# Local attention: values projected for two units at once, out projection in another PSUM bank, wait for the scores moved

## The edit

The values are projected for two units at once, in odd iterations (stage 3 instead of stage 2): three matmuls of 512 columns into the whole of bank 2 take the place of six of 256, and ScalarE evicts both units' values in one activation of 512 columns. The out projection goes to columns 256 to 383 of bank 3, where the PV output has columns 0 to 255. So the out projection waits until ScalarE has read the PV output of the same iteration, and PV of the next iteration waits for the residual. On VectorE the wait for the scores stands ahead of the reciprocal instead of behind it.

```diff
--- before.py
+++ after.py
@@ -903,8 +903,8 @@
 
         ATTN_LOADS, FFN_LOADS = 4, 10
 
-        v_ps, y_ps = banks[2][:, 0:G * DL], banks[2][:, 256:256 + T]
-        oT_ps = banks[3][:, 0:2 * T]
+        v_ps = banks[2]
+        oT_ps, y_ps = banks[3][:, 0:2 * T], banks[3][:, 2 * T:3 * T]
         qkT_ps, pT_ps = banks[4], banks[5]
         s_ps = bank_pair[:, :, 0:2 * T]
         UB = HL // G
@@ -918,7 +918,7 @@
             def load_attention(l):
 
                 if not isinstance(l, int):
-                    wait_apart(sp, L["proj"], l * UNITS)
+                    wait_apart(sp, L["proj"], l * (UNITS // 2))
                     wait_apart(sp, L["rot0"], l * UNITS)
                     wait_apart(sp, L["tab"], l)
                     wait_apart(sp, L["WO"], l * B)
@@ -949,7 +949,7 @@
             return 2 * i + (k - d) // UB
 
         def attention_tensor(pe, l, beside):
-            U, NB = l * UNITS, l * B
+            U, NB, P = l * UNITS, l * B, l * (UNITS // 2)
 
             def emit(k, i, on):
                 first = 8 * i
@@ -982,20 +982,23 @@
                     last.then_inc(L["S"], 1)
                 if on(9):
                     pe.wait_ge(L["pT"], n(9) + 1)
-                    pe.wait_ge(L["v"], n(9) + 1)
+                    pe.wait_ge(L["v"], P + 4 * i + (k - 9) // 2 + 1)
                     if reused(first, k, 9, 1):
                         pe.wait_ge(L["oT"], n(9))
+                    if on(11) and (k - 11) % UB == UB - 1:
+                        pe.wait_ge(L["res"], NB + batch_of(i, k, 11) + 1)
                     for h in range(G):
                         rows = slice(h % 2 * DL, h % 2 * DL + DL)
                         last = nc.tensor.matmul(oT_ps[rows, h // 2 * T:(h // 2 + 1) * T], v_sb[:, (k - 9) % 8, h, :], pTl[:, (k - 9) % 2, h, :], start=True, stop=True)
                     last.then_inc(L["PV"], 1)
-                if on(11) and (k - 11) % UB == UB - 1:
+                if on(11) and not on(9) and (k - 11) % UB == UB - 1:
                     pe.wait_ge(L["res"], NB + batch_of(i, k, 11) + 1)
-                if on(2):
-                    if reused(first, k, 2, 1):
-                        pe.wait_ge(L["v"], n(2))
-                    g = (k - 2) % UB
-                    split_product(v_ps, [x[:, (k - 2) // UB % 2, :] for x in xs], [w[:, 2, g * G * DL:(g + 1) * G * DL] for w in wqkv]).then_inc(L["proj"], 1)
+                if on(3) and k % 2 == 1:
+                    m = P + 4 * i + (k - 3) // 2
+                    if reused(first, k, 3, 2):
+                        pe.wait_ge(L["v"], m)
+                    g = (k - 3) % UB
+                    split_product(v_ps[:, :], [x[:, (k - 3) // UB % 2, :] for x in xs], [w[:, 2, g * G * DL:(g + 2) * G * DL] for w in wqkv]).then_inc(L["proj"], 1)
                 if on(8):
                     pe.wait_ge(L["pn"], n(8) + 1)
                     if reused(first, k, 8, 1):
@@ -1005,8 +1008,8 @@
                     last.then_inc(L["T2"], 1)
                 if on(10) and (k - 10) % UB == UB - 1:
                     pe.wait_ge(L["oT"], n(10) + 1)
-                    if on(2):
-                        pe.wait_ge(L["v"], n(2) + 1)
+                    if on(9):
+                        pe.wait_ge(L["oT"], n(9) + 1)
                     for c in range(OUT_CHUNKS):
                         slot = (k - 10 - (UB - 1) + c // 2) % 8
                         last = nc.tensor.matmul(y_ps, wo[:, c, :], oT[:, slot, c % 2 * T:(c % 2 + 1) * T], start=(c == 0), stop=(c == OUT_CHUNKS - 1))
@@ -1049,11 +1052,11 @@
                     if reused(first, k, 0, 2):
                         act.wait_ge(L["ssum"], n(0) - 1)
                     nc.scalar.activation(sq[:, k % 2, :, :].rearrange("p h n -> p (h n)"), banks[k % 2][:, :], ACT.Square).then_inc(L["square"], 1)
-                if on(2):
-                    act.wait_ge(L["proj"], n(2) + 1)
-                    if reused(first, k, 2, 8):
-                        act.wait_ge(L["PV"], n(2) - 7)
-                    nc.scalar.activation(v_sb[:, (k - 2) % 8, :, :].rearrange("p h n -> p (h n)"), v_ps, ACT.Copy).then_inc(L["v"], 1)
+                if on(3) and k % 2 == 1:
+                    act.wait_ge(L["proj"], P + 4 * i + (k - 3) // 2 + 1)
+                    if reused(first, k, 3, 8):
+                        act.wait_ge(L["PV"], n(3) - 6)
+                    nc.scalar.activation(v_sb[:, (k - 3) % 8:(k - 3) % 8 + 2, :, :].rearrange("p u h n -> p (u h n)"), v_ps[:, :], ACT.Copy).then_inc(L["v"], 1)
                 if on(6):
                     j = (k - 6) % 4
                     act.wait_ge(L["mx"], n(6) + 1)
@@ -1062,7 +1065,7 @@
                     last.then_inc(L["exp"], 1)
                 if on(-2) and (k + 2) % UB == 0:
                     if reused(first, k, -2, 2 * UB):
-                        act.wait_ge(L["proj"], n(-2) - UB)
+                        act.wait_ge(L["proj"], P + 4 * i + (k + 2) // 2 - 2)
                     round_batch(batch_of(i, k, -2), (k + 2) // UB % 2)
             act.add_instruction(mybir.InstLoadActFuncSet(act_func_set_id=6, name=nc.get_next_instruction_name(), engine=mybir.EngineType.Activation))
             act.wait_ge(L["z"], l + 1)
@@ -1097,13 +1100,17 @@
                     if reused(first, k, 1, 4) and k % 2 == 1:
                         dve.wait_ge(L["clamp"], P + 4 * i + (k - 1) // 2 - 1)
                     nc.vector.tensor_reduce(ss[:, (k - 1) // 2 % 2, (k - 1) % 2, :], sq[:, j, :, :], X_AXIS, ALU.add).then_inc(L["ssum"], 1)
+                if on(6):
+                    if reused(first, k, 6, 4):
+                        dve.wait_ge(L["T2"], n(6) - 3)
+                    if on(7):
+                        dve.wait_ge(L["S"], n(6) + 1)
+                    else:
+                        wait_apart(dve, L["S"], n(6) + 1)
                 if on(7):
                     dve.wait_ge(L["exp"], n(7) + 1)
                     nc.vector.reciprocal(ri[:, (k - 7) % 4, :], psums[:, (k - 7) % 4, :]).then_inc(L["ri"], 1)
                 if on(6):
-                    if reused(first, k, 6, 4):
-                        dve.wait_ge(L["T2"], n(6) - 3)
-                    wait_apart(dve, L["S"], n(6) + 1)
                     for h in range(G):
                         last = nc.vector.tensor_tensor_reduce(p[:, (k - 6) % 4, h, :], s_ps[:, h % 2, h // 2 * T:(h // 2 + 1) * T], band_f[:, :], -1.0, -3 * MASKED, ALU.add, ALU.min,
                                                               mx[:, (k - 6) % 4, h:h + 1])
```

## The program it belongs to

```python
DIM, DEPTH, HEADS, DIM_HEAD, WINDOW, QK_SCALE = 128, 6, 16, 64, 32, 8.0

def attn_layer(x, Wqkv, qs, ksc, Wo):
    q, k, v = jnp.split(x @ Wqkv, 3, -1)
    q, k, v = (sh(q), sh(k), sh(v))               # heads apart
    q = l2norm(q) * qs
    k = l2norm(k) * ksc
    q = q * cos * scale + rotate_half(q) * sin * scale
    k = k * cos * inv + rotate_half(k) * sin * inv
    out = local_attention(q, k, v)                # softmax over a band of 32 back
    return out.transpose(0, 2, 1, 3).reshape(b, n, INNER) @ Wo

for i in range(DEPTH):
    x = attn_layer(shift_tokens(x), Wqkv[i], ...) + x
    x = ffn_layer(shift_tokens(x), ...) + x
```

## The kernel as it stood

| what | value |
|---|---|
| median of 3 runs | 4431.28 us (4424.67 to 4432.01) |
| profiled execution: its own time | 4431.28 us |
| profiled execution: span | 4429.5 us |
| PE busy | 4092.6 us, 92% |
| PE weight loads busy | 3272.5 us, 74% |
| DVE busy | 3591.9 us, 81% |
| ACT busy | 3076.9 us, 69% |
| POOL busy | 3008.9 us, 68% |
| mean granted clock of TensorE | 0.976 of full speed |

### Profiler output for the unedited kernel

One profiled execution on the slowest core, in us unless ns is written; L12 is line 12 of the kernel. 1 busy time (PEld: TensorE's weight loads), 2 busy tenths in 40 slices (PEclk: granted clock), 3 DMA queues, 4 the chain that ended last, 5 costly groups with the idle time before them and its releaser, 6 DMA issues.

```text
span 4429.5 us, 114498 instructions
## 1 busy us (share of the span) xinstructions
PE 4092.6 (92%) x32016; PEld 3272.5 (74%) x32016; DVE 3591.9 (81%) x12077; ACT 3076.9 (69%) x11581; POOL 3008.9 (68%) x3393
## 2 busy tenths in 40 slices
PE   7888887999999999989999999999899999999998
PEld 5777775777776777757777767777577777677775
DVE  5666674988878888869888788888688887888885
ACT  1554454888865888838888558888388885688883
POOL 2333332888865888838888568888288885688881
PEclk9999997999999999999999999999999999999998
DMA  4222221000000000000000000000000000000000
GB/s 142 78 83 85 78 77 50 1 0 0 0 20 7 0 0 0 0 26 1 0 0 0 20 7 0 0 0 0 26 1 0 0 0 20 7 0 0 0 0 20
DMA packets 75917, 82.97 MB, mean 19 GB/s; under 512 B 13622, under 2 KB 69396, under 8 KB 74836
## 3 DMA queue, kind: packets, MB, share of 16 engines
q1 hardware_dynamic: 75732, 80.87, 5.7%
HBM read 45.33 MB, written 35.52 MB: 18 GB/s over the span
## 4 chain that ended last, share of the span: by engine, by line
PE 57%; DVE 17%; ACT 14%; issue 9%; POOL 2%; DMA 1%; ACTq 0%; DVEq 0%; SPq 0%; POOLq 0%; PEldq 0%
PE bank L1012 9%; PE bank_pair L981 7%; PE bank L990 6%; PE bank L456 6%; PE bank L972 4%; PE bank L1004 4%; PE bank L458 4%; PE bank L457 4%; ACT sq L1051 4%; ACT p L1061 3%; DVE own_crossed L1085 3%; DVE own_crossed L1087 2%; DVE ss L1099 2%; DVE p L1108 2%; PE bank_pair L1196 2%
## 5 line engine op out<-in xcount | busy, mean ns | idle before, releaser
L1061 ACT ACTIVATE p<-p,mx 128x128 f32<-128x128 f32 x3072 | 1198.1, 404 | 14.3 <-DVE mx L1108 14.2
L1145 POOL TENSOR_TENSOR rot<-own_crossed 128x512 f32<-128x512 f32 x768 | 983.9, 1281 | 28.9 <-DVE own_crossed L1087 28.9
L1155 POOL TENSOR_TENSOR p<-p,ri 128x512 f32<-128x512 f32 x768 | 801.3, 1043 | 53.6 <-DVE ri L1102 53.6
L1139 POOL TENSOR_TENSOR rot<-rot,rn 128x512 f32<-128x512 f32 x768 | 803.9, 1047 | 0.0
L1108 DVE CUSTOM_DVE_ANT_0 p<-bank_pair,band_f 128x128 f32<-128x128 f32 x3072 | 694.7, 283 | 80.2 <-issue 75.3
L456 PE MATMUL bank<-wqkv_hi,xs_lo 128*128 128x512 f32 (+1 forms) x1536 | 670.4, 436 | 38.4 <-POOL xs_lo L1128 23.8
L1041 ACT ACTIVATE qkT<-bank 128x512 f32<-128x512 f32 x768 | 454.4, 592 | 328.1 <-PE bank L972 327.8
L1061 ACT ACTIVATION_READ_ACCUMULATOR p<-p,mx 128x1 f32 x3072 | 620.1, 202 | 0.0
L1115 DVE COPY pTl<-bank 128x512 f32<-128x512 f32 x768 | 531.1, 691 | 102.3 <-PE bank L1004 100.6
L981 PE MATMUL bank_pair<-qkT 64*128 64x128 f32 x6144 | 550.4, 298 | 3.6 <-DVE mx L1108 2.8
L1085 DVE TENSOR_TENSOR own_crossed<-bank,rot_tab 128x512 f32<-128x512 f32 x768 | 524.3, 683 | 11.2 <-ACT sq L1051 10.4
(11 more groups left out here) (195 smaller groups left out, 7520.9 us busy)
## 6 DMA issues: line engine op xcount, KB each, us to landing
pos_scratch<-pos_sb SPq DMA_DIRECT2D x32, 1020.0 KB, 4.3
sc<-pos_scratch SPq DMA_DIRECT2D x32, 512.0 KB, 4.0
own_crossed<-in_L_ffn_Wqkv SPq DMA_DIRECT2D x6, 1536.0 KB, 6.6
ctx_sb<-in_ctx SPq DMA_DIRECT2D x32, 128.0 KB, 3.4
wo<-in_L_ffn_Wo SPq DMA_DIRECT2D x6, 512.0 KB, 7.2
mrow<-in_mask_BxS_fk SPq DMA_DIRECT2D x1, 2048.0 KB, 7.7
x_all<-in_x SPq DMA_DIRECT2D x4, 512.0 KB, 8.8
out<-res SPq DMA_DIRECT2D x8, 256.0 KB, 2.3
```

The lines of the kernel that those rows point to most:

```text
L1061: last = nc.scalar.activation(p[:, j, h, :], p[:, j, h, :], ACT.Exp, bias=mx[:, j, h:h + 1], scale=-1.0, accum_out=psums[:, j, h:h + 1])
L1139: nc.gpsimd.tensor_tensor(rot[:, j4, :, :], rot[:, j4, :, :], rn[:, jr, (k - 4) % 2, :].unsqueeze(2).to_broadcast([128, 2 * G, DL]), ALU.m ...
L1145: nc.gpsimd.tensor_tensor(rot[:, j4, :, :], own[:, j4, :, :], crossed[:, j4, :, :], ALU.add).then_inc(L["rot0"], 1)
L1155: nc.gpsimd.tensor_tensor(p[:, j, :, :], p[:, j, :, :], ri[:, j, :].unsqueeze(2).to_broadcast([128, G, T]), ALU.mult).then_inc(L["pn"], 1)
```

## Timing with the edit

The edit saved 2.8% of the run time.

The changed kernel takes 4306.65 us in the median (4305.36 to 4307.5, 4 runs) against 4429.9 us before (4 runs): a ratio of 0.9723, 95% interval 0.9706 to 0.974, so 123 us faster. The profiled executions span 4305.4 and 4429.5 us.

A forecast was written before the change was run, and what follows sets the result against it. A loop through four engines (PE, ScalarE, POOL and back by the transposes) was taken to bound each batch. 0.48 plus 0.26 us, together 0.74 us, over some 185 batches gave 137 us off: 4295 us, range 4260 to 4350.

The forecast's parts named there:

- the wait is worth 0.48 us a batch: PE's out projection no longer waits for the value copy sharing its bank: 0.48 us, 88.8 us over 180 places.
- the attention output, which the out projection now waits for, is long done: At PE's out projection: ScalarE's copy of the attention output, its new condition, has long ended; no cost sized.
- moving the value copy out of the even iteration gives 0.26 us a batch, since a loop through POOL and ScalarE sets the period: ScalarE, even iteration after the out projection: no value copy ahead of the first exponential, 0.26 us off the loop.
- PE's narrower work is not passed on, as POOL is gapless: PE saves a little by three matmuls for six; POOL, gapless before the transposes, does not pass it on.
- the loop that the prediction described: Out projection, scores and values, ScalarE's chain to the rounding, POOL to its normalization, transposes: sets the 15.96 us batch.
- 185 batches at the full gain: Attention layers: 0.74 us saved in each of some 185 of 192 batches, 137 us.
- the new wait for the residual is met: PV on PE: residual wait lies about an iteration's projections and scores behind the out projection, so should cost nothing.
- the wait for the scores moves only idle time: VectorE: waiting for scores ahead of the reciprocal delays it only where VectorE would wait next anyway.
- uneven iterations might make the engines wait for each other: Rival: POOL, VectorE, ScalarE wait 0.3 us in each of two pairs, PV too; 0.8 us lost, about 4445 us; slower 0.06.

## Looking back

### Why the prediction was right, and where it was not

**Main cause.** The out projection stopped waiting for the value copy: from one out projection to the next, inside a layer, it took 15.951 us and takes 15.162 us (the steady interval, one batch). With its output moved to the bank of the attention output and nothing else changed, the kernel took 4315.19 us against 4426.51: 111 us, where the whole change brings 120 us against the same runs. With the whole change in place but that wait put back, now for a copy of 512 columns (0.62 us in place of 0.39), it took 4457.82 us, slower than before. Values and out projection shared a bank, so PE had to stand still between T2, the transposes of the probabilities, and the out projection until ScalarE, which had the attention output and the squares to do first, had read the values. In the new bank what must have been read is the attention output, which ScalarE copies ahead of the squares and the values. The Trainium skill ("PSUM — Partial Sum Buffer", PSUM bank collisions raise a hardware error) has two engines on the same bank and the same quadrant of 32 partitions at once as an error, at different addresses too; by that rule a neighbour in a bank is chosen by when its reader is done. No run here had such a collision. What the traces show is the price of keeping the two apart: 1.08 us from T2 to the out projection with the values as neighbour, 0.43 us with the attention output.

**Step: the wait is worth 0.48 us a batch.** Right in kind, too small in size: it was worth 0.73 us (steady interval 15.951 to 15.221 us with the bank alone). The 0.48 us are what the trace shows between the modelled end of T2 and the start of the out projection. A gapless PE starts the next group before that end, so the start-to-start time shrank by 1.08 - 0.43 = 0.65 us, and the group behind the wait got 0.07 to 0.08 us shorter as well. The Trainium skill ("Trainium Kernel Development and Optimization", Performance Expectations) calls matmul busy time a bad metric for how close a kernel is to its limit, because matmuls are pipelined. The trace agrees: PE read 97% busy, 3% short of full, with a wait that cost 4.6% of the interval (0.73 of 15.951 us).

**Step: the attention output, which the out projection now waits for, is long done.** Done, but not long: in the changed kernel its copy ends 0.31 us ahead of the out projection, and no wait is left in the steady state.

```profile
1016.36 0.38 ACT L1049 ACTIVATE oT<-bank 128x256 f32<-128x256 f32 x1
```

**Step: moving the value copy out of the even iteration gives 0.26 us a batch, since a loop through POOL and ScalarE sets the period.** Wrong for the kernel before. With POOL's normalization halved there, POOL fell to 77% busy and the steady interval stayed at 15.947 against 15.951 us. POOL's normalization did end 0.08 us ahead of the transposes in the trace, but the same transposes come 0.45 to 0.47 us after the start of the value projection in every unit of the batch, whether POOL had ended 0.08 or 2.75 us before: PE's own order held them. That row was read as a release because the two times lie close. On ScalarE's side the 0.26 us were not there either. With the bank alone moved, and a value copy still in every even iteration, 0.73 of the 0.79 us a batch were won. And with the merged copy in place and the wait kept, the interval was 16.02 us, and ScalarE came to the value copy that PE waits for as late after PV (probabilities times values) of the even iteration as before (4.87 to 4.98 us against 4.96 to 4.99 us): the time freed went into a wait of 0.25 us for VectorE's maxima.

**Step: PE's narrower work is not passed on, as POOL is gapless.** Half right. What the merge adds to the bank move is 15.221 - 15.162 = 0.06 us a batch, and there POOL does begin to hold PE: T2 of one even iteration in two waits 0.05 to 0.10 us for the normalization, and with six narrow matmuls in place of three wide ones, which take up to 0.04 us longer, the interval stayed at 15.161 us while that wait shrank. The first interval of a layer, in which T2 waits for nothing yet, gives PE's own sum: 15.22 us on average with the bank alone, 15.12 us with the six narrow ones, 15.09 us with the three wide ones. So the loop that the prediction described is about where the changed kernel has arrived, not where it started. The links of it can be followed in the changed kernel: PV releases ScalarE's copy, its exponentials end in the rounding, and POOL runs from that to the normalization with no gap.

```profile
1006.28 0.39 ACT L1049 ACTIVATE oT<-bank 128x256 f32<-128x256 f32 x1 [0.64 <-PE bank L992]
...
1009.14 0.41 POOL L1135 TENSOR_TENSOR xs_lo<-zS,xs_hi 128x128 fp32r<-128x128 f32 x1 [1.29 <-ACT xs_hi L1025]
...
1011.77 1.04 POOL L1162 TENSOR_TENSOR p<-p,ri 128x512 f32<-128x512 f32 x1
```

The normalization ends at 1012.81 and T2 starts at 1012.86. So PE's own sum, 15.09 us, no longer sets the 15.16 us. That this loop does is argued from the waits and the equal intervals; POOL was not relieved in the changed kernel.

**Step: 185 batches at the full gain.** Too many. 0.74 x 185 = 137 us was forecast. Measured were 0.789 us in 162 steady intervals, 128 us, and 5 us from the first intervals of the six layers. The drain of a layer, its last three intervals, has hardly a value copy to wait for, so little was to be won there, and it lost 2.3 us a layer, 14 us in all. That the forecast of 0.74 us lies so near to the 0.789 us is luck: a wait sized 0.25 us too small was filled up by 0.26 us for a move that brought next to nothing, and with the batches counted too many the sum came out 14 us above the 123 us measured.

**Step: the new wait for the residual is met.** True in the steady state (PE 99.9% busy). In the drain it is not: VectorE has feed-forward work ahead of the residual there, PV waits 3.12 us for it, and PE's granted clock falls earlier, 6.2 us after the start of the last but one out projection and not 7.5 us. Over 20 us around the end of the layer, after and then before:

```profile
1258.00:1278.00 20.00, 14.39 (x87) 11.94 (x88) 8.00 (x23) 3.59 (x13) 3.66 (x4) 0.74 0.07 16
```

```profile
1282.00:1302.00 20.00, 15.32 (x111) 12.17 (x110) 10.03 (x33) 5.83 (x23) 6.18 (x6) 0.83 0.05 11
```

The clock averages 0.74 in place of 0.83 of full speed. The Trainium skill ("TensorE: Matmul & The Clock Gate", What's actually happening) names two states of the clock, 1.2 and 2.4 GHz; by that the mean is time at half speed. The trace agrees: the granted clock reads 1.00 up to 1264 us and 0.50 from 1266 to 1274 us, and after the 3.12 us in which PE stood still the same four transposes of T2 take 1.12 us, not 0.66. With the drain's last two out projections in bank 2, so that PV no longer waits for the residual, the kernel took 4297.85 us, 9 us less; the clock stayed as low there (0.73 over 20 us at the end of the first layer).

**Step: the wait for the scores moves only idle time.** Right. With that wait put back behind the reciprocal the kernel took 4303.32 us, no slower; VectorE's 75.3 us of idle time moved from one instruction to the one before it.

**Step: uneven iterations might make the engines wait for each other.** They hardly did. From PV to T2 an odd iteration takes 1.39 in place of 1.05 us and an even one 0.59 us. ScalarE's wait for VectorE's maxima grew from 14.2 to 45.7 us over the kernel, but on PE no wait appears in the steady state beyond the 0.05 to 0.10 us above.

### What to carry to other kernels

Where two results share a bank, pair a result with one whose reader is done early in the consumer engine's order, not with one that is read last; and look at what the pairing makes wait where the pipeline drains. The price of a wait on PE is read from start to start, with and without it, not from the idle time that the trace shows. That another engine ends just before an instruction starts is not yet a release: compare the same instruction's distance to its predecessor in iterations where that engine is early.

### What the runs showed of the hardware

- Three matmuls of 512 columns take 0.80 us start to start on PE as a group, six of 256 columns with twice as many weight loads 0.81 to 0.83 us. As two separate groups of three, each after a PV group and with a wait of its own, the narrow ones took 0.46 us each. One eviction of 512 columns on ScalarE takes 611 ns against 2 x 393 ns, 67 us less busy time over the kernel; what that alone is worth in time no run shows.
- T2's four transposes take 0.35 to 0.36 us to the start of the next projection when they follow the value projection, and 0.41 to 0.42 us when they follow PV, whose matmuls write 64 partitions. The changed order has T2 behind PV in every other iteration, so two of four pay 0.06 us, half of what merging seemed to save on PE (4 x 0.46 - 2 x 0.80 = 0.24 us); the first interval of a layer shrank by 0.125 us from the bank move alone to the whole change. Why the transposes take longer was not tried.
